# Four graph layers on one core: loops written out, the leaky unit as one activation, and residual features updated in place

## The chip, the cores and the metric

The kernel runs on one core of a Trainium2 chip. A core has five engines with instruction streams of their own: TensorE (PE; its weight loads are shown as PEld), VectorE (DVE), ScalarE (ACT), GpSimd (POOL) and SyncE (SP, which here only starts transfers). They meet at semaphores. The metric is the device time of one execution in microseconds (us), the median of several runs.

## The reference

N = 4096 nodes, F = 128 features, a dense 4096 x 4096 adjacency in fp32. Four residual layers follow one another, and each starts with h = max(layernorm(x), 0):

```python
x = x + (adj.T @ h) / adj.sum(axis=0)                       # layer 0, "message"
x = x + relu((D1 (adj + I) D1 @ h) @ weight)                # layer 1, D = degree ** -0.5
x = x + relu(D2 (adj + I) D2 @ (h @ W.T + b))               # layer 2
u, v = h, v_node_feats                                      # layer 3
for _ in range(3):
    v = mlp(adj @ u, uv weights)                            # mlp: three times leaky_relu(x @ W + b, 0.01)
    u = mlp(adj @ v, vu weights)
x = x + v
```

The last u isn't used, so layer 3 multiplies by the adjacency five times. With the one of layer 0 and the two of layers 1 and 2 that is eight passes p = 0 to 7 over a 64 MB matrix.

## The kernel before

**Tiling.** A pass is cut in four superchunks of 1024 output nodes (SC = 4, WIDE = 1024), numbered G = 4 p + s through the program. In a superchunk k runs over the 32 tiles of 128 source nodes (KT = 32). One step k has one piece of adjacency, 128 x 1024 fp32, 512 KB. The pieces of four k (KEPT) stay in SBUF from pass 1 on, the other 28 are streamed by SP into a ring of seven (`ring`).

**Work of one k, passes 1 to 7.** ACT rounds the piece to fp32r (`hi`, L406), DVE subtracts to get the remainder (`lo`, L610), and PE multiplies h_lo by hi, h_hi by hi and h_hi by lo, two matmuls of 512 columns each (L858, L861, L871), into two PSUM banks, one for each half h = 0, 1 of the superchunk. There are four buffers of hi and four of lo; ACT waits for PE to have used piece n - 4 before it writes hi again, and SP waits for DVE to have read a slot of the ring. Pass 0 multiplies fp32 pieces without the split (L839), and ACT meanwhile sums the rows.

**Tails.** What is done with a finished superchunk stands in the k steps of the next one: `slots` takes (step of half 0, step of half 1, function), and each engine runs its part of the tail right behind its bulk work of that k. The order on each engine is therefore written out by hand. In passes 3 to 7 a tail is an MLP: `biased` on ACT (L475: PSUM plus bias, to `cols`), `leaky` on DVE (L704: max(0.01 v, v), `cols` to `rows`), `layer` on PE (L914, the next weight matrix), three times over, and then `weigh_v` (L930) or, at the very end, `turn_v` (L922), `add_out` on DVE (L712) and a store. In passes 0 to 2 DVE makes x + result in `rows` (`add_message` L634, `add_conv` L668), takes its statistics (`norm_stats` L530), copies `rows` back to `xs` (in `norm_aggr`, L538), aggregates (L541), adds epsilon (L547), and after POOL has made the inverse root (L759) normalises `rows` (`norm_rows` L553). POOL also adds the identity to the diagonal tiles of streamed pieces in passes 1 and 2 (L801).

**Loops.** `whole_program` lays out the superchunks. Some stretches are written out, others are loops (`Fori`) on an engine's own registers. Pass 0 is written out on all engines, passes 1 and 2 on PE and ACT but not on SP and DVE (there superchunks 1 and 2 of a pass are a loop); passes 3 to 6 are, on every engine, two rounds of one outer loop (`ROUNDS = 2`, L224) whose body holds inner loops (L211, L208 on SP) and single superchunks, and pass 7 is a loop of its own (L231). Superchunk 20 ends the first round and superchunk 21 begins the second. After the last superchunk one tail stands alone (`run(None, ...)`).

Of the kernel before, what the change touches and what calls it, by code (L numbers as in the profile page):

```python
# [7 lines left out]
ALU = mybir.AluOpType  # L8
# [33 lines left out]
ROUNDS = 2  # L42


def build(nc, x, adj, adj_t, w_l1, w_l2t, b_l2, mlp_w, mlp_b, out):
    with ExitStack() as ctx:
# [93 lines left out]
        x_kept = sems("x_kept", 2)  # L140
# [8 lines left out]
        pre_ready = [sems(f"pre{i}_ready", 2) for i in (1, 2)]  # L149
        act_ready = [sems(f"act{i}_ready", 2) for i in range(3)]  # L150
# [40 lines left out]
        def whole_program(eng, superchunk, tails, refill, between, last_tail, unrolled=(0,)):  # L191

            def rest(base, p, kind):
                if p in unrolled:  # L200
                    for s in range(1, SC):
                        steps = tails[kind](base + s - 1, s - 1)
                        if s == SC - 1 and refill is not None:
                            steps = joined(steps, refill[kind](base))
                        superchunk(base + s, p, s, steps)
                    return
                if refill is None:
                    with eng.Fori(1, SC) as s:  # L208
                        superchunk(base + s, p, s, tails[kind](base + s - 1, s - 1))
                    return  # L210
                with eng.Fori(1, SC - 1) as s:  # L211
                    superchunk(base + s, p, s, tails[kind](base + s - 1, s - 1))
                superchunk(base + SC - 1, p, SC - 1,
                           joined(tails[kind](base + SC - 2, SC - 2), refill[kind](base)))
# [4 lines left out]
            superchunk(SC, 1, 0, tails["message_end"](SC - 1, SC - 1))  # L219
            rest(SC, 1, "conv1")  # L220
            superchunk(2 * SC, 2, 0, tails["conv1_end"](2 * SC - 1, SC - 1))
            rest(2 * SC, 2, "conv2")
            superchunk(3 * SC, 3, 0, tails["conv2_end"](3 * SC - 1, SC - 1))
            with eng.Fori(0, ROUNDS) as r:  # L224
                base = MLP0 * SC + r * (2 * SC)
                rest(base, 3, "uv")
                superchunk(base + SC, 4, 0, tails["uv_end"](base + SC - 1, SC - 1))
                rest(base + SC, 4, "vu")
                superchunk(base + 2 * SC, 5, 0, tails["vu_end"](base + 2 * SC - 1, SC - 1))
# [752 lines left out]
```

## Time and profile before

| | |
|---|---|
| median of 3 runs | 1627.69 us (1627.24 to 1630.64) |
| the profiled execution | 1627.49 us, its span 1625.7 us |
| PE busy | 1601.0 us, 98% |
| PE weight loads busy | 1331.3 us, 82% |
| DVE busy | 1290.2 us, 79% |
| ACT busy | 1247.6 us, 77% |
| POOL busy | 127.2 us, 8% |
| HBM traffic over the span | 302 GB/s |

The stages on PE: pass 0 to about 240 us, passes 1 and 2 to about 635 us, passes 3 to 7 to 1613.75 us, and then the last tail. PE's busy time is modelled from starts, and matmuls overlap, so 98% alone doesn't say that PE sets the time; the distance from one start to the next does. In a timeline, "x2" means two instructions merged in one line, and the start is that of the first.

### The profile page before, as it was taken

To read this page: it belongs to the slowest core of one execution; us is meant where nothing else is said; L and a number is where in the kernel's file an instruction comes from. 1 tells how busy PE (TensorE), PEld (TensorE's weight loads), DVE (VectorE), ACT (ScalarE), POOL (GpSimd) and SP (SyncE) were. 2 spreads that over 40 slices of the span, in tenths; PEclk is the share of its full clock that TensorE was granted. 3 is DMA by queue.
4 is the path that set the end of the run, shared out by engine and by line. 5 is a ranking of instruction groups with operands and counts; after the bars stand their busy time and mean duration, and the time that the engine had idled before them with its cause. 6 is when DMAs were issued, how large, how long until landed. Compare 5 with 4: busy or idle time off the path is not lost.

```text
span 1625.7 us, 26690 instructions
## 1 busy us (share of the span) xinstructions
PE 1601.0 (98%) x8176; PEld 1331.3 (82%) x8176; DVE 1290.2 (79%) x1650; ACT 1247.6 (77%) x1528; POOL 127.2 (8%) x117
## 2 busy tenths in 40 slices
PE   7999999999999999999999999999999999999998
PEld 7999996888788887877778877778877788877786
DVE  4202139999999999988988889888898888988896
ACT  6766777778787787877887778777787777877775
POOL 2200131120402303000000000000000000000000
PEclk9999999999999999999999999999999999999999
DMA  9998989888888898888888888888888888889994
GB/s 319 354 324 320 323 319 357 309 312 292 279 299 308 302 311 303 313 293 295 310 307 304 295 294 297 308 284 302 289 295 313 297 309 301 295 293 306 320 328 147
DMA packets 142670, 492.76 MB, mean 303 GB/s; under 512 B 15441, under 2 KB 23633, under 8 KB 142561
## 3 DMA queue, kind: packets, MB, share of 16 engines
q1 hardware_dynamic: 134160, 486.86, 86.3%
q10 hardware_dynamic: 7920, 3.93, 0.8%
q8 instruction: 58, 0.95, 0.2%
q0 software_dynamic: 480, 0.59, 0.1%
q14 instruction: 52, 0.42, 0.1%
HBM read 489.23 MB, written 2.10 MB: 302 GB/s over the span
## 4 chain that ended last, share of the span: by engine, by line
PE 73%; DVE 5%; issue 2%; ACT 2%; POOL 1%; DMA 1%; DVEq 0%; ACTq 0%; SPq 0%
PE ps L871 22%; PE ps L858 22%; PE ps L861 22%; PE ps L914 4%; DVE lo L610 3%; PE ps L930 2%; DMA ring<-in_adj_t 1%; ACT hi L406 1%; POOL ring L801 1%; DVE stats L530 1%; DVE rows L553 0%; PE ps L908 0%; PE ps L887 0%; PE ps L894 0%; POOL rstd L759 0%
## 5 line engine op out<-in xcount | busy, mean ns | idle before, releaser
L610 DVE TENSOR_TENSOR lo<-ring,hi 128x1024 fp32r<-128x1024 f32 x784 | 945.0, 1226 | 123.0 <-ACT hi L406 91.0
L406 ACT ACTIVATE hi<-ring 128x1024 fp32r<-128x1024 f32 x784 | 825.0, 1059 | 251.9 <-PE ps L871 222.8
L858 PE MATMUL ps<-hi,h_lo 128*128 128x512 f32 x1792 | 592.9, 412 | 2.8 <-ACT hi L406 2.8
L871 PE MATMUL ps<-lo,h_hi 128*128 128x512 f32 x1792 | 556.7, 392 | 6.2 <-DVE lo L610 5.6
L861 PE MATMUL ps<-hi,h_hi 128*128 128x512 f32 x1792 | 553.4, 390 | 0.0
L858 PEld LDWEIGHTS ps<-hi,h_lo 128*128 128x128 f32 x1792 | 330.1, 188 | 98.6 <-issue 39.8
L871 PEld LDWEIGHTS ps<-lo,h_hi 128*128 128x128 f32 x1792 | 332.8, 188 | 86.6 <-DVE lo L610 18.0
L861 PEld LDWEIGHTS ps<-hi,h_hi 128*128 128x128 f32 x1792 | 336.3, 188 | 73.0
L839 PE MATMUL ps<-kept,ring 128*128 128x129 f32 x2048 | 231.8, 277 | 8.4 <-ACT kept L354 8.4
L839 PEld LDWEIGHTS ps<-kept,ring 128*128 128x128 f32 x2048 | 231.6, 194 | 8.3 <-issue 8.3
L389 ACT ACTIVATE hi<-ring 128x1024 fp32r<-128x1024 f32 x128 | 134.9, 1054 | 67.3 <-DMA ring<-in_adj 63.4
L610 DVE TENSOR_TENSOR lo<-kept,hi 128x1024 fp32r<-128x1024 f32 x112 | 137.1, 1224 | 20.2 <-PE ps L871 9.9
L406 ACT ACTIVATE hi<-kept 128x1024 fp32r<-128x1024 f32 (+1 forms) x112 | 118.8, 1060 | 29.5 <-PE ps L871 28.3
L704 DVE SCALAR_TENSOR_TENSOR rows<-cols 128x512 f32<-128x512 f32 x120 | 82.1, 685 | 6.3 <-ACT cols L475 6.3
L475 ACT ACTIVATE cols<-ps,mb 128x512 f32<-128x512 f32 (+1 forms) x120 | 80.5, 672 | 7.1 <-PE ps L871 4.3
L914 PE MATMUL ps<-rows,mw 128*128 128x512 f32 x160 | 81.4, 592 | 2.1 <-DVE rows L704 2.1
L759 POOL TENSOR_TENSOR rstd<-var_eps,minus_half 128x4 f32<-128x4 f32 x32 | 46.1, 1440 | 378.0 <-DVE var_eps L547 378.0
L801 POOL TENSOR_TENSOR ring<-ring,ident 128x128 f32<-128x128 f32 x56 | 59.3, 1074 | 75.4 <-DMA ring<-in_adj_t 75.1
L617 DVE RECIPROCAL inv_raw<-ps 128x4 f32<-128x4 f32 x8 | 1.4, 177 | 70.6 <-PE ps L839 70.6
L643 DVE TENSOR_REDUCE row_sum<-row_part 128x4 f32<-128x16 f32 x8 | 1.4, 169 | 62.0 <-ACT hi L389 62.0
L561 DVE SCALAR_TENSOR_TENSOR h_lo<-h_next,h_hi 128x512 fp32r<-128x512 f32 x42 | 29.0, 690 | 15.6 <-ACT h_hi L347 15.6
L914 PEld LDWEIGHTS ps<-rows,mw 128*128 128x128 f32 x160 | 29.8, 188 | 10.4 <-DVE rows L704 4.3
(71 smaller groups left out, 463.8 us busy)
## 6 DMA issues: line engine op xcount, KB each, us to landing
ring<-in_adj_t SPq DMA_DIRECT2D x784, 512.0 KB, 5.2
ring<-in_adj SPq DMA_DIRECT2D x128, 512.0 KB, 5.7
kept<-in_adj_t SPq DMA_DIRECT2D x16, 512.0 KB, 7.0
out<-xs ACTq DMA_DIRECT2D x8, 256.0 KB, 4.8
xs<-in_x ACTq DMA_DIRECT2D x7, 256.0 KB, 8.0
xs<-in_x SPq DMA_DIRECT2D x1, 256.0 KB, 3.0
mw<-in_L_gnn_uv_W POOLq DMA_DIRECT2D x3, 64.0 KB, 5.6
mw<-in_L_gnn_vu_W POOLq DMA_DIRECT2D x3, 64.0 KB, 5.4
```

The source lines that it names most:

```text
L389: eng.activation(hi[:, k % HI, :], ring[:, n % RING, :], ACT.Copy, accum_out=row_part[:, k, s:s + 1]).then_inc(row_summed, 1)
L406: eng.activation(hi[:, k % HI, :], piece_source(k, s, G), ACT.Copy).then_inc(hi_ready, 1)
L475: op = eng.activation(cols[:, h, :, :].rearrange("p q f -> p (q f)"), acc(s % 2, h) if i == 0 else tail(h), ACT.Identity, bias=mb[:, b:b + 1])
L610: eng.tensor_tensor(lo[:, k % LO, :], piece_source(k, s, G), hi[:, k % HI, :].bitcast(F32), ALU.subtract).then_inc(lo_ready, 1)
L704: eng.scalar_tensor_tensor(out=rows[:, h, :, :], in0=v, scalar=SLOPE, in1=v, op0=ALU.mult, op1=ALU.max).then_inc(act_ready[i][h], 1)
L759: eng.tensor_tensor(to, var_eps[:, h, :], minus_half[:, 0:TH], ALU.pow)\
L801: eng.tensor_tensor(own, own, ident[:, :], ALU.add).then_inc(diag_added, 1)
L839: op = eng.matmul(nodes(s % 2, j), ring[:, n % RING, j * P:(j + 1) * P], h0[:, k, :], start=k == 0 and j % 2 == 0, stop=k == KT - 1, skip_ ...
L858: eng.matmul(acc(s % 2, h), b[:, k, :], hi[:, k % HI, h * BANK:(h + 1) * BANK], start=first, stop=False)
L861: eng.matmul(acc(s % 2, h), a[:, k, :], hi[:, k % HI, h * BANK:(h + 1) * BANK], start=False, stop=False)
L871: op = eng.matmul(acc(s % 2, h), a[:, k, :], lo[:, k % LO, h * BANK:(h + 1) * BANK], start=False, stop=last)
L914: eng.matmul(tail(h), mw[:, 3 * kind + i, :], rows[:, h, :, :].rearrange("p q f -> p (q f)"), start=True, stop=True).then_inc(lin_done[i - ...
```

## The change

Three edits.

**Loops.** Every engine's program is written out: superchunk for superchunk, with no `Fori` and no register arithmetic. Counts that were register values are constants.

**Leaky unit.** `biased` gives `leaky_relu(x + b)` in one ACT instruction (`ACT.Prelu`, alpha 0.01) from PSUM straight to `rows`; `leaky` on DVE, the semaphores `pre_ready` and one of three `act_ready` are gone, and PE's `layer` waits for ACT.

**Residual in place.** `add_message` and `add_conv` write their sum to `xs`, statistics and normalisation read `xs`, and the copy L538 with its semaphore `x_kept` is gone.

```diff
-        def whole_program(eng, superchunk, tails, refill, between, last_tail, unrolled=(0,)):
+        def whole_program(superchunk, tails, refill, between, last_tail):
...
-            with eng.Fori(0, ROUNDS) as r:
-                base = MLP0 * SC + r * (2 * SC)
-                rest(base, 3, "uv")
...
-            with eng.Fori(1, SC) as s:
-                superchunk(base + s, 7, s, tails["last"](base + s - 1, s - 1))
-            run(None, tails["last"](base + SC - 1, SC - 1))
+            for p, kind, end in ((1, "conv1", "message_end"), (2, "conv2", "conv1_end"), (3, "uv", "conv2_end"),
+                                 (4, "vu", "uv_end"), (5, "uv", "vu_end"), (6, "vu", "uv_end"), (7, "last", "vu_end")):
+                base = p * SC
+                superchunk(base, p, 0, tails[end](base - 1, SC - 1))
+                rest(base, p, kind)
+            run(None, tails["last"](8 * SC - 1, SC - 1))
...
-                    op = eng.activation(cols[:, h, :, :].rearrange("p q f -> p (q f)"),
-                                        acc(s % 2, h) if i == 0 else tail(h), ACT.Identity, bias=mb[:, b:b + 1])
-                    op.then_inc(acc_copied if i == 0 else pre_ready[i - 1][h], 1)
+                    op = eng.activation(rows[:, h, :, :].rearrange("p q f -> p (q f)"),
+                                        acc(s % 2, h) if i == 0 else tail(h), ACT.Prelu, bias=mb[:, b:b + 1],
+                                        alpha=SLOPE)
+                    op.then_inc(acc_copied if i == 0 else act_ready[i - 1][h], 1)
...
-                if t0 is not None:
-                    eng.tensor_scalar(xs[:, bass.ds(t0, TH), :], rows[:, h, :, :], 1.0, None, ALU.mult)\
-                       .then_inc(x_kept[h], 1)
...
-                    op = eng.scalar_tensor_tensor(out=rows[:, h, q, :], in0=nodes(s % 2, h * TH + q, 0, P),
+                    op = eng.scalar_tensor_tensor(out=xt, in0=nodes(s % 2, h * TH + q, 0, P),
...
-                eng.tensor_tensor(rows[:, h, :, :], cols[:, h, :, :], xs[:, bass.ds(tile0(G, s, h), TH), :], ALU.add)\
-                   .then_inc(x_updated[h], 1)
+                xt = xs[:, bass.ds(tile0(G, s, h), TH), :]
+                eng.tensor_tensor(xt, cols[:, h, :, :], xt, ALU.add).then_inc(x_updated[h], 1)
...
-                norm_stats(h, norm_turn(G), rows[:, h, :, :])
+                norm_stats(h, norm_turn(G), xs[:, bass.ds(tile0(G, s, h), TH), :])
...
-                    eng.wait_ge(x_kept[h], G + 1)
...
-            def leaky(i):
-                def step(h, G, s):
...
-                    v = cols[:, h, :, :]
-                    eng.scalar_tensor_tensor(out=rows[:, h, :, :], in0=v, scalar=SLOPE, in1=v,
-                                             op0=ALU.mult, op1=ALU.max).then_inc(act_ready[i][h], 1)
...
-                    eng.wait_ge(act_ready[i - 1][h], mlp_turn(G) + 1)
+                    if i == 1:
+                        eng.wait_ge(acc_copied, copies(G, h))
+                    else:
+                        eng.wait_ge(act_ready[i - 2][h], mlp_turn(G) + 1)
```

The order of the instructions on ACT where the first round of the outer loop ends (superchunk 20) and the next superchunk starts. Before, with the branch of L224:

```order
746 L406 ACTIVATE hi<-ring 128x1024
747 L405 REGISTER_ALU
748 L406 ACTIVATE hi<-kept 128x1024
749 L224 REGISTER_ALU
750 L224 COMPARE_AND_BRANCH
751 L231 UNCONDITIONAL_BRANCH
```

The same engine after, at such a place between two superchunks and on into the first MLP steps of the next:

```order
546 L381 ACTIVATE hi<-ring 128x1024 x7
547 L381 ACTIVATE hi<-kept 128x1024
548 L381 ACTIVATE hi<-ring 128x1024 x4
549 L450 ACTIVATE rows<-ps,mb 128x512
550 L381 ACTIVATE hi<-ring 128x1024 x2
551 L450 ACTIVATE rows<-ps,mb 128x512
```

Branch and register instructions are gone and the rounding of the next superchunk follows directly; the activation of the MLP stands where it stood and writes `rows`.

DVE in the MLP tail of pass 7, from the superchunk's fourth k on, before:

```order
1240 L610 TENSOR_TENSOR lo<-ring,hi 128x1024
1241 L700 ISA
1242 L704 SCALAR_TENSOR_TENSOR rows<-cols 128x512
1243 L606 REGISTER_ALU
1244 L609 REGISTER_ALU
1245 L610 TENSOR_TENSOR lo<-ring,hi 128x1024
```

DVE in pass 7 after:

```order
605 L582 TENSOR_TENSOR lo<-ring,hi 128x1024 x7
606 L582 TENSOR_TENSOR lo<-kept,hi 128x1024
607 L582 TENSOR_TENSOR lo<-ring,hi 128x1024 x7
608 L582 TENSOR_TENSOR lo<-kept,hi 128x1024
609 L582 TENSOR_TENSOR lo<-ring,hi 128x1024 x6
610 L671 TENSOR_TENSOR xs<-ps,xs 128x512
```

Nothing but the last step of the tail, `add_out`, is left between DVE's subtractions there.

DVE in a tail of pass 1, half 1, before (k = 16 to 18):

```order
246 L530 BN_STATS stats<-rows 128x6 x4
247 L606 REGISTER_ALU
248 L609 REGISTER_ALU
249 L610 TENSOR_TENSOR lo<-ring,hi 128x1024
250 L538 TENSOR_SCALAR xs<-rows 128x512
251 L541 BN_AGGR mean_var<-stats 128x2 x4
252 L547 TENSOR_SCALAR var_eps<-mean_var 128x4
253 L674 TENSOR_TENSOR cols<-ps,bl 128x512
```

The same place after:

```order
186 L641 TENSOR_TENSOR xs<-cols,xs 128x512
187 L582 TENSOR_TENSOR lo<-ring,hi 128x1024
188 L506 BN_STATS stats<-xs 128x6 x4
189 L582 TENSOR_TENSOR lo<-ring,hi 128x1024
190 L513 BN_AGGR mean_var<-stats 128x2 x4
191 L519 TENSOR_SCALAR var_eps<-mean_var 128x4
192 L646 TENSOR_TENSOR cols<-ps,bl 128x512
```

The copy between the subtraction and the aggregation is gone, the sum goes to `xs`, and the rest keeps its order.

## Rows read from the trace of the kernel before

**Rows 1.** Page, part 1: engine, busy us (share) xinstructions

```profile
PE 1601.0 (98%) x8176; PEld 1331.3 (82%) x8176; DVE 1290.2 (79%) x1650; ACT 1247.6 (77%) x1528; POOL 127.2 (8%) x117
```

**Rows 2.** Waits, 640 to 1000 us: total us, times, longest us

```profile
ACT hi L406 <- PE ps L871: 72.9, 199, 0.7
...
PEld ps L858 <- issue: 13.5, 56, 0.2
```

**Rows 3.** Timeline of PE, one k apart: start us, us

```profile
902.65 0.62 PE L858 MATMUL ps<-hi,h_lo 128*128 128x512 f32 x2
...
904.02 0.61 PE L858 MATMUL ps<-hi,h_lo 128*128 128x512 f32 x2
```

**Rows 4.** Chain that ended last, two superchunks' first MLP layer: start us, us

```profile
740.07 0.86 PE ps L914 x2
...
789.03 0.86 PE ps L914 x2
```

**Rows 5.** By stretch: PE, PEld, DVE, ACT, POOL busy; granted clock, DMA share, GB/s

```profile
50.00:100.00 50.00, 50.00 (x450) 50.00 (x449) 9.08 (x44) 33.03 (x59) 2.04 (x2) 1.00 0.94 339
...
750.00:800.00 50.00, 50.00 (x221) 39.84 (x220) 43.38 (x42) 40.02 (x43) 0.00 (x0) 1.00 0.87 300
```

**Rows 6.** Timeline around 1075 us, where the second round of the loop begins

```profile
1073.80 3.90 ACT L406 ACTIVATE hi<-ring 128x1024 fp32r<-128x1024 f32 x4 [3.51 <-PE ps L871]
1074.02 0.61 PE L871 MATMUL ps<-lo,h_hi 128*128 128x512 f32 x2
...
1077.46 0.72 PE L858 MATMUL ps<-hi,h_lo 128*128 128x512 f32 x2 [2.83 <-ACT hi L406]
```

**Rows 7.** Waits, whole span: PE's weight loads for nothing visible, and for DVE

```profile
PEld ps L858 <- issue: 39.8, 153, 3.2
PEld ps L871 <- DVE lo L610: 18.0, 36, 1.2
```

**Rows 8.** DMA queues, 240 to 640 us: packets, MB, share of 16 engines

```profile
q8 instruction: 14, 0.23, 0.2%
```

**Rows 9.** The same, 640 to 1000 us, inside the first round

```profile
q8 instruction: 10, 0.16, 0.2%
```

**Rows 10.** Groups of instructions by line and shape: busy us, mean ns, idle before

```profile
L406 ACT ACTIVATE hi<-ring 128x1024 fp32r<-128x1024 f32 x784 | 825.0, 1059 | 251.9 <-PE ps L871 222.8 <-POOL ring L801 21.0 <-issue 2.8
...
L475 ACT ACTIVATE cols<-ps,mb 128x512 f32<-128x512 f32 x98 | 65.8, 672 | 7.1 <-PE ps L871 4.3 <-PE ps L914 2.8
...
L538 DVE TENSOR_SCALAR xs<-rows 128x512 f32<-128x512 f32 x16 | 6.7, 420 | 0.1
...
L341 ACT ACT_TABLE_LOAD x1 | 1.3, 1283 | 0.7 <-PEq L973 0.7
```

**Rows 11.** Timeline of the last tail, half 0, one layer

```profile
1616.42 0.69 ACT L475 ACTIVATE cols<-ps,mb 128x512 f32<-128x512 f32 x1 [1.36 <-PE ps L914]
1617.14 0.69 DVE L704 SCALAR_TENSOR_TENSOR rows<-cols 128x512 f32<-128x512 f32 x1 [1.34 <-ACT cols L475]
...
1617.88 1.99 PE L914 MATMUL ps<-rows,mw 128*128 128x512 f32 x4 [0.65 <-DVE rows L704]
...
1619.05 0.69 ACT L475 ACTIVATE cols<-ps,mb 128x512 f32<-128x512 f32 x1 [1.08 <-PE ps L914]
```

**Rows 12.** Timeline of DVE and PE in superchunk 5, half 1's tail

```profile
316.70 0.42 DVE L538 TENSOR_SCALAR xs<-rows 128x512 f32 x1
317.04 0.37 DVE L541 BATCH_NORM_AGGREGATE mean_var<-stats 128x2 f32<-128x6 f32 x4
...
318.40 0.61 PE L861 MATMUL ps<-hi,h_hi 128*128 128x512 f32 x2
319.47 0.73 PE L871 MATMUL ps<-lo,h_hi 128*128 128x512 f32 x2 [0.45 <-DVE lo L610]
```

**Rows 13.** Timeline of PE, an early and the last of ten delayed bursts

```profile
259.99 0.74 PE L871 MATMUL ps<-lo,h_hi 128*128 128x512 f32 x2 [0.41 <-DVE lo L610]
...
662.32 0.66 PE L894 MATMUL ps<-ident,rows 128*128 128x128 f32 x4
```

More of the change, by code:

```diff
@@ L41 @@
 MLP0 = 3
-ROUNDS = 2
+LAST = 7
 def build(nc, x, adj, adj_t, w_l1, w_l2t, b_l2, mlp_w, mlp_b, out):
@@ L148, in build @@
         lin_done = [sems(f"lin{i}_done", 2) for i in (1, 2)]
-        pre_ready = [sems(f"pre{i}_ready", 2) for i in (1, 2)]
-        act_ready = [sems(f"act{i}_ready", 2) for i in range(3)]
+        act_ready = [sems(f"act{i}_ready", 2) for i in (1, 2)]
         v_turned = sems("v_turned", 2)
@@ L189, in joined @@
             return {k: first.get(k, []) + second.get(k, []) for k in first.keys() | second.keys()}
-        def whole_program(eng, superchunk, tails, refill, between, last_tail, unrolled=(0,)):
+        def whole_program(superchunk, tails, refill, between, last_tail):
+            nothing = lambda base: {}
             def rest(base, p, kind):
[L200 to L207, printed above, removed]
-                    with eng.Fori(1, SC) as s:
[L209 to L214, printed above, removed]
+                for s in range(1, SC):
+                    steps = tails[kind](base + s - 1, s - 1)
+                    if s == SC - 1:
+                        steps = joined(steps, refill.get(kind, nothing)(base))
+                    superchunk(base + s, p, s, steps)
             superchunk(0, 0, 0, tails["start0"])
@@ L311, in superchunk @@
                     if k in KEPT:
-                        if p == 1 and isinstance(s, int):
+                        if p == 1 and s == 0:
                             eng.wait_ge(pieces_used, FIRST)
@@ L400, in bulk @@
                         eng.wait_ge(kept_landed[s * len(KEPT) + KEPT.index(k)], 16)
-                    if isinstance(G, int) and n < FIRST + HI:
+                    if n < FIRST + HI:
                         eng.wait_ge(row_summed, n - HI + 1)
@@ L542, in norm_aggr @@
                 op.then_inc(aggr_done[h], 1)
-                if not (isinstance(o, int) and o == 0):
+                if o > 0:
                     eng.wait_ge(rstd_ready[h], o)
@@ L606, in bulk @@
                     eng.wait_ge(hi_ready, n - FIRST + 1)
-                    if not (isinstance(G, int) and n < FIRST + LO):
+                    if n >= FIRST + LO:
                         eng.wait_ge(pieces_used, n - LO + 1)
@@ L715, in mlp @@
             def mlp(*more):
-                return lambda G, s: slots([(4, 6, leaky(0)), (10, 12, leaky(1)), (16, 18, leaky(2)), *more], G, s)
+                return lambda G, s: slots([*more], G, s)
             def message(direct, *more):
@@ L743, in weights_here @@
                 eng.wait_ge(w_landed, 16 * WEIGHT_LOADS)
-            whole_program(eng, superchunk, tails, refill, weights_here, lambda: None)
+            whole_program(superchunk, tails, refill, weights_here, lambda: None)
         @block.gpsimd
@@ L782, in inv_root_degrees @@
                    .then_inc(deg_pow_ready, 1)
-            with eng.Fori(0, SC - 2) as G:
+            for G in range(SC - 2):
                 for h in range(2):
@@ L952, in weights_here @@
                 eng.wait_ge(w_landed, 16 * WEIGHT_LOADS)
-            nothing = dict.fromkeys(("message", "conv1", "conv2", "uv", "vu"), lambda base: {})
-            whole_program(eng, superchunk, tails, nothing,
-                          weights_here, lambda: None, unrolled=(0, 1, 2))
+            whole_program(superchunk, tails, {}, weights_here, lambda: None)
 _INS = ["x", "adj", "L1_gnn_weight", "L2_gnn_W", "L2_gnn_b"] + [
```

38 lines of the change are left out of this document (11 added, 27 removed).

## The prediction, made before the changed kernel ran

> **What bounds the kernel now.** I read the busy shares first, then the waits by stage, then PE's timeline. PE is busy 98% of the span and DVE and ACT under 80% [rows 1]. That alone proves little, since PE's busy time is modelled, so the waits of the long MLP stage (passes 3 to 7, from 635 us) come next: there ACT waits for PE, DVE waits for ACT, and PE and its weight loads show no wait for another engine worth counting, only issue gaps of at most 0.2 us [rows 2]. The timeline confirms it: one k, six matmuls, takes 904.02 - 902.65 = 1.37 us, 0.23 us for each, one right behind the other [rows 3]. A whole superchunk of that stage takes 789.03 - 740.07 = 48.96 us [rows 4]: 32 k of 1.36 us are 43.5, and the tail's own matmuls make the other 5.4. The same 48.96 stands between all superchunks of the first round. The clock is granted in full (1.00) in every stretch of 50 us up to 1600 [rows 5], which is the upper of TensorE's two levels, 2.4 GHz, so nothing is to be had there either. For most of the run, then, work taken from DVE is worth nothing. The change can only gain where PE stands still, and I looked for those places: (a) the seam of the two rounds at 1075 us, the one place in its stage where PE is idle for more than 0.3 us [rows 6]; (b) passes 1 and 2, where DVE does the layer norms as well and is late with `lo` now and then [rows 7]; (c) the last tail, after 1613.75 us, where nothing runs beside it.
>
> **Written out loops.** At the seam PE's last matmul group starts at 1074.02 and lasts two starts of 0.23, so the next was due at 1074.47; it starts at 1077.46 [rows 6]. That is 2.99 us lost. ACT had been idle 3.51 us just before, its first new `hi` was done at 1074.9, and PE itself was another 2.5 us late: each engine had its own pause, at the place where its program jumps back by half a pass and more. The inner loops jump back one superchunk and show nothing of the kind: 48.96 us again. With the jump gone there is no reason for the pause, PE's next operand is ready as at any other seam between superchunks, and the gain is 3.0 us. Register instructions also go from all engines; PE is back to back with them, so I take nothing. What is added is a longer program to be fetched. The trace has both cases: 14 packets on the larger instruction queue in 400 us where PE and ACT are written out [rows 8], 10 in 360 us where everything is a loop [rows 9]. Code is fetched over and over today, at 0.03 packets per us either way, and with 0.2% of the DMA time. And all 39.8 us that PE's weight loads wait for nothing visible [rows 7] are gaps behind fp32 matmuls of the MLP (13.5 of them in the 360 us of [rows 2]) and the seam; none lies in passes 1 and 2, which PE runs as straight code. So the price is nothing, with the bounds under the rivals.
>
> The Trainium skill, page "Runtime: NRT & Kernel Launch", section "Instruction fetch mechanics", says that straight code is prefetched while it runs, and that a taken branch outside the small window of fetched pages has to wait for its page. By that rule the seam's pause goes altogether; the trace agrees, with 2.99 us at the far jump and no gap at the near ones.
>
> **The leaky unit.** 120 instructions leave DVE and none is added to ACT, where `biased` stays one instruction of 512 columns from PSUM, 672 ns [rows 10]. In passes 3 to 7 this hides under PE's 48.96 us and gives nothing. In the last tail it is on the path. There half 0 goes ACT 1616.42, DVE 1617.14, PE 1617.88, ACT 1619.05 [rows 11], 2.63 us a layer. Without DVE the step from ACT to PE shrinks from 1.46 to about 0.73, so a layer is 0.73 + 1.17 = 1.90 us. Half 1 follows half 0 by 0.86 us, as long as PE takes for a layer, and 2 x 0.86 = 1.72 is below 1.90, so PE isn't what is late next; half 1 keeps its distance. Three layers give 3 x 0.73 = 2.2 us. No row shows ACT's parametric function. Its nearest rows are the same instruction with the identity, 672 ns, which I take, and the one of twice the columns, L406 at about 1060, which would cost 3 x 0.39 = 1.2 us here; from below, dropping nothing makes it faster than 672 ns. Bounds of this term: 1.0 to 2.3 us.
>
> The Trainium skill, page "ScalarE: Activation LUTs", section "Rules for kernel authors", would have such max and multiply work on VectorE, not ScalarE. By that rule the change would be a loss. Here ACT makes the pass from PSUM already, for the bias, so the function adds no instruction to it; by the rows DVE's 0.73 us a layer is saved, and I go by them.
>
> **Residual in place.** 24 copies leave DVE, 16 of them at 420 ns [rows 10], the others a little longer. Six lie in pass 0, where DVE is busy 9 of 50 us and PE all of them [rows 5], and are worth nothing. The other 18 lie in superchunks 4 to 12. From the copy's start to the next instruction's it is 317.04 - 316.70 = 0.34 us [rows 12], so 6 us of DVE time go. How much reaches PE? Right after such a copy PE's matmul on `lo` starts 1.07 us behind the one before it, where 0.45 would do: 0.62 lost [rows 12]. PE's timeline from 240 to 664 us has ten bursts of such gaps behind a copy (one of the first at 259.99, the last at 662.32 us [rows 13]), and each can give back the smaller of its gap and 0.34: that sums to 3.1 us. All that PE's weight loads wait for late `lo` is 18.0 us in 36 waits [rows 7], part of it hidden under matmuls; from start to start of the matmuls, all gaps of passes 1 and 2 make 11 us. The lower bound is zero, where the loss is set by POOL's diagonal adds or by ACT instead, which the copy doesn't touch. I take 2.3, nearer to the upper end since DVE works without a pause from the copy to the gap in the rows that I followed.
>
> **The sum.** 3.0 + 2.2 + 2.3 = 7.5 us off the profiled execution's 1627.49 is 1620.0. The span was 1625.7, so 1.8 us lie around it, unchanged. The median, 1627.69, is 0.2 above that execution, so it makes no difference. **1620.0 us**, 0.46% faster.
>
> **Rivals.**
> (A) The seam's pause isn't the jump but something that comes at that point anyway (buffers between passes). For it: ACT's idle time is put down to PE. Against: the other pass seams of the round show 48.96 us. Then 1623.0.
> (B) Slower: straight code starves an engine. Instruction packets arrive beside a load stream that takes 87% of the DMA time [rows 5], and in passes 3 to 7 the programs of SP and DVE are now streamed too. For it: 3.0 us is what one late fetch costs at the seam. Price: the larger queue has 10 packets in 360 us [rows 9], some 27 in passes 3 to 7, so at 0.28 us a packet the whole gain of 7.5 is gone, and at 1 us each the time is 1620 + 27 = 1647. It decides where a packet is asked for less than its landing time before it is needed. Against: PE's straight code in passes 1 and 2 shows no such gap.
> (C) The parametric function isn't in the table that is loaded, and each change between it and the copy of L406 costs a load of 1.28 us [rows 10]. Six switches there and back make 15.4 us in a superchunk of 49 where ACT has 10 to spare [rows 5], 5 us over, times 20: 1720. The program as built holds one load, so it would have to happen otherwise.
> (D) The DVE relief counts for more, since a late `lo` also moves ACT, the ring and the next loads. All 11 us of PE's gaps in passes 1 and 2 gone: 1627.5 - 3.0 - 2.2 - 11 = 1611.
> (E) The parametric function doesn't do what it says and works as another. The time would be that of the forecast.
>
> **How the numbers follow.** Forecast with E 0.79, within 1617.5 to 1623 by the bounds of its terms; A 0.07; B 0.06, of which half stays within 0.2% of before; C 0.02; D 0.06. What a measurement of this kernel can tell from no change is about 0.2%, 3.3 us, so "faster" means below 1624.4: forecast, A and D give 0.90, from which I take 0.01 for unfavourable sums of the lower bounds. Same 0.05, slower 0.06. The range 1617.0 to 1623.5 leaves out D, C and most of B and some of the forecast's own edge.
>
> **What would show it.** Right: no gap near the start of superchunk 21, and 48.96 us throughout passes 3 to 7; the leaky unit at about 670 ns; 1.9 us from layer to layer in the last tail; fewer weight-load waits for `lo` than 18 us. Wrong: issue gaps over 0.3 us on PE at even distances (B), an activation of over 700 ns or table loads (C), gaps in passes 1 and 2 of the same sum (lower bound of the third term).

## The result, and the profile after

The changed kernel takes 1614.0 us (1613.37 to 1614.46, 4 runs) against 1628.4 before on the same chip (4 runs too, one more than in the table of the first profile): ratio 0.991, 95% interval 0.9892 to 0.9927. The forecast was 1620.0, with a range of 1617.0 to 1623.5. The sign was right, but 14.4 us came where 7.5 were expected, and the time lies 3.0 us below the low end of the range.

The page of the changed kernel, busy time and instructions of each engine (before: [rows 1]), the larger instruction queue (packets, MB, share), and two groups by line (busy us, mean ns | idle before):

```profile
PE 1596.0 (99%) x8176; PEld 1332.1 (83%) x8176; DVE 1227.3 (76%) x1506; ACT 1248.8 (77%) x1528; POOL 124.8 (8%) x117
...
q8 instruction: 64, 1.05, 0.3%
...
L817 PEld LDWEIGHTS ps<-hi,h_lo 128*128 128x128 f32 x1792 | 330.3, 188 | 95.1 <-issue 36.5
...
L450 ACT ACTIVATE rows<-ps,mb 128x512 f32<-128x512 f32 x120 | 80.4, 671 | 5.7 <-PE ps L830 4.4
```

And of the waits over the whole span (total us, times, longest us), the one for DVE's `lo` (before: [rows 7]):

```profile
PEld ps L830 <- DVE lo L582: 10.2, 24, 0.7
```

DVE has 144 instructions and 63 us less, PE's weight loads wait for a late `lo` 10.2 us where it was 18.0, ACT is as busy as it was, and the parametric function takes 671 ns where the identity took 672 [rows 10].

The chain that ended last, first MLP layer of superchunks 20 and 21 (start us, us), where the pause was [rows 6]:

```profile
1025.07 0.86 PE ps L876 x2
...
1074.03 0.86 PE ps L876 x2
```

The same two before:

```profile
1033.83 0.86 PE ps L914 x2
...
1085.91 0.86 PE ps L914 x2
```

They are now 48.96 us apart; before it was 52.08 there and 48.96 between the superchunks on either side, as in [rows 4]. The pause is gone: 3.1 us.

The last tail, half 0, timeline (before: [rows 11]):

```profile
1603.81 0.69 ACT L450 ACTIVATE rows<-ps,mb 128x512 f32<-128x512 f32 x1 [0.64 <-PE ps L876]
...
1605.72 0.69 ACT L450 ACTIVATE rows<-ps,mb 128x512 f32<-128x512 f32 x1 [0.36 <-PE ps L876]
```

A layer now takes 1605.72 - 1603.81 = 1.91 us, as forecast (1.90), in place of 2.63, and from the first activation of half 0 to its transposes 4.55 us are left of 6.73: 2.2 us.

So in these two traces two of three terms are exact, and what is missing lies ahead of pass 3. In PE's timelines I took the start of each superchunk's first matmul. The table has the length of superchunks 4 to 12 in us, for these two kernels and for those of the next section (one profiled execution each):

```
superchunk             4      5      6      7      8      9      10     11     12     start of 4
before                 49.90  49.60  49.71  50.97  48.54  48.56  48.45  49.62  47.56  239.88
after                  48.47  48.31  48.38  50.35  48.53  47.46  47.50  48.89  47.29  238.85
e1_unrolled_only       48.81  48.92  48.95  51.10  48.54  47.91  47.96  49.54  47.27  239.26
e3_unrolled_noleaky    49.53  48.82  48.93  51.09  48.55  48.01  47.96  49.54  47.27  239.21
e2_unrolled_inplace    49.37  48.34  48.38  50.19  48.47  47.46  47.50  49.03  47.29  238.99
e6_copy_later          50.06  48.49  48.96  51.03  48.51  47.61  47.81  49.48  47.26  239.75
e4_rounds_out          49.58  49.60  49.71  50.96  48.58  48.34  48.76  49.63  47.57  239.15
f1_sp_p12_out          50.26  49.31  49.41  50.99  48.61  48.33  48.74  49.53  47.57  239.12
f2_dve_p12_out         49.47  48.87  48.94  50.95  48.58  47.78  47.97  49.67  47.29  239.87
g1_waits_swapped       49.48  49.31  49.13  51.47  48.59  48.15  48.29  50.01  47.29  239.17
j1_bulk_only_loops     49.92  49.02  49.14  50.96  48.57  48.29  48.26  49.68  47.30  239.94
f4_copy_twice          50.29  49.39  49.87  51.49  49.20  48.44  49.00  50.56  47.89  239.03
a_again                49.61  48.34  48.38  50.32  48.50  47.46  47.50  48.87  47.29  238.48
e8_all_identity        49.56  48.34  48.38  50.30  48.52  47.46  47.50  49.00  47.29  239.43
k1_norm_on_act         48.00  48.35  48.38  50.56  48.38  47.46  47.52  49.04  47.26  239.23
```

From before to after, passes 1 and 2 (superchunks 4 to 11) and superchunk 12 lose 7.7 us and the start of superchunk 4 comes 1.0 us earlier. How far can a single trace be trusted? Three groups of kernels run the same program in these superchunks: before and `e4_rounds_out`; `e1_unrolled_only` and `e3_unrolled_noleaky`; after, `a_again` and `e8_all_identity`. In each group superchunks 5, 6, 9 and 10 together repeat to 0.1 us (196.3 and 196.4, 193.7 and 193.7, 191.7 three times), and one alone to 0.1 us, but in the first group to 0.3. Superchunk 4 and its start don't repeat: the three traces of the changed program come to the start of superchunk 5 at 287.3, 288.1 and 289.0 us. So 1 us or more of what the first two rows differ by there can be chance.

### The profile page after: what moved, and what is told of

The parts are those of the page before. It is cut to its first block, busy times and chain, and to the rows that moved or that the text cites. A ratio compares the mean times of both kernels' runs of the same rounds, so it can differ in the third digit from the quotient of the medians.

```text
span 1611.6 us, 22627 instructions
## 1 busy us (share of the span) xinstructions
PE 1596.0 (99%) x8176; PEld 1332.1 (83%) x8176; DVE 1227.3 (76%) x1506; ACT 1248.8 (77%) x1528; POOL 124.8 (8%) x117
## 4 chain that ended last, share of the span: by engine, by line
PE 80%; DVE 3%; issue 1%; DMA 1%; POOL 0%; ACT 0%; DVEq 0%
PE ps L830 24%; PE ps L817 24%; PE ps L820 24%; PE ps L876 4%; PE ps L892 2%; DVE lo L582 2%; DMA ring<-in_adj_t 1%; POOL ring L760 0%; PE ps L846 0%; PE ps L867 0%; PE ps L860 0%; PE ps L853 0%; DVE rows L525 0%; DVE stats L506 0%; DVE h_lo L533 0%
## 5 line engine op out<-in xcount | busy, mean ns | idle before, releaser
L817 PEld LDWEIGHTS ps<-hi,h_lo 128*128 128x128 f32 x1792 | 330.3, 188 | 95.1 <-issue 36.5
L830 PEld LDWEIGHTS ps<-lo,h_hi 128*128 128x128 f32 x1792 | 333.9, 188 | 79.3 <-DVE lo L582 10.2
L381 ACT ACTIVATE hi<-kept 128x1024 fp32r<-128x1024 f32 x112 | 118.8, 1061 | 19.5 <-PE ps L830 17.9
L450 ACT ACTIVATE rows<-ps,mb 128x512 f32<-128x512 f32 x120 | 80.4, 671 | 5.7 <-PE ps L830 4.4
L525 DVE TENSOR_SCALAR rows<-xs,mean_var,rstd 128x128 f32<-128x128 f32 x104 | 30.6, 356 | 10.7 <-POOL rstd L718 7.1
```

Source lines behind the costliest of these rows:

```text
L381: eng.activation(hi[:, k % HI, :], piece_source(k, s, G), ACT.Copy).then_inc(hi_ready, 1)
L450: op = eng.activation(rows[:, h, :, :].rearrange("p q f -> p (q f)"), acc(s % 2, h) if i == 0 else tail(h), ACT.Prelu, bias=mb[:, b:b + 1] ...
L817: eng.matmul(acc(s % 2, h), b[:, k, :], hi[:, k % HI, h * BANK:(h + 1) * BANK], start=first, stop=False)
L830: op = eng.matmul(acc(s % 2, h), a[:, k, :], lo[:, k % LO, h * BANK:(h + 1) * BANK], start=False, stop=last)
```

## Experiments

**First four: each edit by itself.** My theory was that the copy is worth more than its own time, because DVE's epsilon step (L547 before) releases POOL's inverse root and the diagonal adds queued behind it (L801), and these release ACT. The rival: DVE's and SP's own loops in passes 1 and 2 cost PE time that the prediction took as nothing.

`e1_unrolled_only`:

```diff
-            with eng.Fori(0, ROUNDS) as r:
...
+            for p, kind, end in ((1, "conv1", "message_end"), (2, "conv2", "conv1_end"), (3, "uv", "conv2_end"),
...
-            with eng.Fori(0, SC - 2) as G:
+            for G in range(SC - 2):
```

That is `whole_program` as in the changed kernel, on all engines, while `leaky` and the copy stay.

> The kernel before with every engine's program written out; leaky unit on VectorE and the copy of the residual stay. The changed kernel gained 14 us where 7.5 were forecast, and 8.8 of them by the end of pass 2 instead of 2.3. Theory 1 (the copy is worth more than its own time, since VectorE's epsilon step releases GpSimd's diagonal adds, which release ScalarE): only the pause between the two rounds goes, 3 us, about 1625; PE's excess in passes 1 and 2 stays as before. Rival (loops on VectorE and SyncE in passes 1 and 2 cost PE the missing 6.5 us): about 1618.5.

Measured: 1619.97 us (4 runs) against 1628.6, ratio 0.9944 (0.9928 to 0.9961). Written out loops alone give 8.7 us where 3.0 were forecast. In the table superchunks 5, 6, 9 and 10 lose 2.6 us, exactly the four that were loops on DVE and SP; 7, 8 and 11, always written out, lose nothing (0.05 more). The rest of the trace's 7.7 us is 3.1 at the pause, 1.7 in superchunk 4 and its start (which vary by as much on their own), 0.3 in superchunk 12.

`e2_unrolled_inplace`, e1 and

```diff
-                eng.tensor_tensor(rows[:, h, :, :], cols[:, h, :, :], xs[:, bass.ds(tile0(G, s, h), TH), :], ALU.add)\
-                   .then_inc(x_updated[h], 1)
+                xt = xs[:, bass.ds(tile0(G, s, h), TH), :]
+                eng.tensor_tensor(xt, cols[:, h, :, :], xt, ALU.add).then_inc(x_updated[h], 1)
...
-                    eng.tensor_scalar(xs[:, bass.ds(t0, TH), :], rows[:, h, :, :], 1.0, None, ALU.mult)\
-                       .then_inc(x_kept[h], 1)
```

The rest of the edit (`add_message`, statistics and normalisation on `xs`) is that of the changed kernel.

> All programs written out and the residual updated in place; the leaky unit stays as two instructions. Theory 1: 3 us of the pause and 7 to 8.5 us in passes 1 and 2, about 1616 to 1617. Rival (loops on VectorE): the step from the run with written out loops alone is only 2 to 3 us.

Measured: 1616.21 us, 3.8 below e1. In superchunks 5 to 12 it is 3.5 us. That is neither the 7 of my theory nor the 2.3 of the prediction.

`e3_unrolled_noleaky`, e1 and

```diff
-                    op = eng.activation(cols[:, h, :, :].rearrange("p q f -> p (q f)"),
+                    op = eng.activation(rows[:, h, :, :].rearrange("p q f -> p (q f)"),
                                         acc(s % 2, h) if i == 0 else tail(h), ACT.Identity, bias=mb[:, b:b + 1])
```

DVE's `leaky` is gone too, and PE's `layer` waits for ACT, so this kernel leaves the leaky unit out of the computation.

> All programs written out, the copy stays, and ScalarE's bias step writes the operand of the next layer itself; the leaky unit is left out of the computation (bias only). All theories: against the run with written out loops alone 2.2 us less, all of it in the last tail, which falls from 2.63 to 1.9 us a layer, and nothing in passes 3 to 7, where the distance of superchunks stays 48.96 us.

Measured: 1618.29 us, 1.7 below e1. The superchunks of passes 3 to 7 keep 48.96 us, and the last tail goes from 6.7 to 4.6 us.

`e8_all_identity`, the changed kernel with

```diff
-                                        acc(s % 2, h) if i == 0 else tail(h), ACT.Prelu, bias=mb[:, b:b + 1],
-                                        alpha=SLOPE)
+                                        acc(s % 2, h) if i == 0 else tail(h), ACT.Identity, bias=mb[:, b:b + 1])
```

> The changed kernel with the identity in place of the parametric function, so the leaky unit is left out of the computation. If the parametric function costs ScalarE what the identity does: within 0.5 us of the changed kernel, 1614, and the activation takes 672 ns in both. If the function is dearer: shorter by three times the difference, in the last tail.

Measured: 1614.73 us, 0.7 above the changed kernel, with the same tail (a layer in 1.90 us) and its activations at 671 ns; in its trace the difference is in superchunk 4 and its start. The function costs what the identity does. This kernel leaves the leaky unit out as well.

**Which loop, and what of it.** `f1_sp_p12_out` and `f2_dve_p12_out` write out passes 1 and 2 on one engine each (DVE's line; SP's call gets the same last argument):

```diff
-            whole_program(eng, superchunk, tails, refill, weights_here, lambda: None)
+            whole_program(eng, superchunk, tails, refill, weights_here, lambda: None, unrolled=(0, 1, 2))
```

> The kernel before with SyncE alone written out in passes 1 and 2; all its other loops stay, VectorE's too. With everything written out, superchunks 5, 6, 9 and 10, the ones that were loops on VectorE and SyncE, each became 0.5 to 0.8 us shorter, 2.6 us in all. If the register forms of SyncE's transfers are the cause (pieces asked for later, so GpSimd's diagonal adds later): these four shrink as much here, from 49.60, 49.71, 48.56 and 48.45 us to about 48.9, 48.95, 47.9 and 47.95. If it is VectorE's loop: nothing here, 1628.

> The kernel before with VectorE alone written out in passes 1 and 2, SyncE still looping there. If VectorE's register arithmetic (some two register instructions before each subtraction) holds it back: superchunks 5, 6, 9 and 10 shrink by the 2.6 us, to about 1626. If it is SyncE's loop: nothing here, 1628.

Measured: 1629.14 us with SP written out, ratio 1.0002 (0.9992 to 1.0011); 1625.77 with DVE, ratio 0.9983 (0.9973 to 0.9993). PE's timeline, first matmul of superchunk 6 and of superchunk 7, before:

```profile
339.38 0.61 PE L858 MATMUL ps<-hi,h_lo 128*128 128x512 f32 x2
...
389.09 0.62 PE L858 MATMUL ps<-hi,h_lo 128*128 128x512 f32 x2
```

The same in `f2_dve_p12_out`:

```profile
338.21 0.62 PE L858 MATMUL ps<-hi,h_lo 128*128 128x512 f32 x2
...
387.15 0.62 PE L858 MATMUL ps<-hi,h_lo 128*128 128x512 f32 x2
```

49.71 us become 48.94. Over superchunks 5, 6, 9 and 10 DVE alone gives 2.8 us; SP alone 0.6 in superchunks 5 and 6, while 9 and 10 are as in `e4_rounds_out`, which has SP's loops, and nothing in the timed runs. It is DVE's loop, all but that 0.6 us at most.

**Where in the loop.** DVE's durations are the same in both forms. What differs is how long after the end of `hi` its `lo` starts. Timeline before, in superchunk 5:

```profile
310.60 1.08 ACT L406 ACTIVATE hi<-kept 128x1024 fp32r<-128x1024 f32 x1
...
311.92 1.23 DVE L610 TENSOR_TENSOR lo<-kept,hi 128x1024 fp32r<-128x1024 f32 x1 [0.49 <-ACT hi L406]
```

and after:

```profile
307.50 1.07 ACT L381 ACTIVATE hi<-kept 128x1024 fp32r<-128x1024 f32 x1
...
308.60 1.23 DVE L582 TENSOR_TENSOR lo<-kept,hi 128x1024 fp32r<-128x1024 f32 x1 [0.37 <-ACT hi L381]
```

The `hi` ends at 310.60 + 1.08 = 311.68, so its `lo` starts 0.24 us later; after, 308.60 - 308.57 = 0.03. From 700 to 1000 us, where all counts are registers before, the starts that wait for a `hi` come 0.12 us after its end for pieces of the ring (32 of 33 starts, one at 0.25) and 0.24 for kept pieces (8); in the changed kernel 52 such starts all have 0.03. DVE's program with the semaphores each instruction waits for shows why; before, in the loop:

```
237 L609 REGISTER_ALU [waits hi_ready]
238 L610 TENSOR_TENSOR lo<-ring,hi 128x1024 [waits pieces_used]
```

A count that is a register value has to be made by a register instruction, and the wait that was written first (hi_ready, the one that comes last) ends up on that instruction, ahead of the subtraction. DVE waits for `hi` before it has made the second count and reached the subtraction. A kept piece has one more instruction in between, for its address. Written out, the order is the other way round without anyone asking for it: `pieces_used` stands on a wait of its own, ahead, and the subtraction itself waits for hi_ready. `g1_waits_swapped` keeps all loops and writes hi_ready last:

```diff
-                    eng.wait_ge(hi_ready, n - FIRST + 1)
                     if not (isinstance(G, int) and n < FIRST + LO):
                         eng.wait_ge(pieces_used, n - LO + 1)
+                    eng.wait_ge(hi_ready, n - FIRST + 1)
```

> The kernel before, all loops kept, with the two waits ahead of VectorE's subtraction in the other order. In the loops the wait on hi_ready stands on a register instruction, and only then is the count for pieces_used made and the subtraction dispatched; swapped, the register instruction takes pieces_used, which has long come, and the subtraction itself waits for hi_ready. Theory 2 (that dispatch behind the wait is what VectorE's loops cost PE in passes 1 and 2): from the end of a hi to the start of its lo 0.03 us in place of 0.12 to 0.24, and superchunks 5, 6, 9 and 10 fall to near the 48.87, 48.94, 47.78 and 47.97 us of the kernel with VectorE written out; about 1626, the pause between the rounds staying. Rival (the loop's cost lies in the number of register instructions or in fetching): 49.6, 49.7, 48.6 and 48.5 us as before.

Measured: 1628.7 us against 1627.5, ratio 1.0009 (0.9999 to 1.0018): no gain. In the looped superchunks the starts fell to 0.03 us for pieces of the ring and 0.15 for kept ones, and the four lost 1.4 us together, but the written out 7 and 11 gained 0.9. The cause is the same in reverse: in written out code the swap puts hi_ready on the wait of its own and `pieces_used` on the subtraction. A kept piece early in superchunk 7, timeline before:

```profile
395.70 1.06 ACT L406 ACTIVATE hi<-kept 128x1024 fp32r<-128x1024 f32 x1 [0.18 <-PE ps L871]
396.79 1.23 DVE L610 TENSOR_TENSOR lo<-kept,hi 128x1024 fp32r<-128x1024 f32 x1 [1.04 <-ACT hi L406]
```

and with the waits swapped:

```profile
393.70 1.06 ACT L406 ACTIVATE hi<-kept 128x1024 fp32r<-128x1024 f32 x1 [0.18 <-PE ps L870]
394.86 1.23 DVE L609 TENSOR_TENSOR lo<-kept,hi 128x1024 fp32r<-128x1024 f32 x1 [1.04 <-ACT hi L406]
```

0.03 us became 0.10, and the same in every such start of superchunks 7 and 11. `j1_bulk_only_loops` swaps in the looped superchunks alone:

```diff
-                    eng.wait_ge(hi_ready, n - FIRST + 1)
+                    if isinstance(n, int):
+                        eng.wait_ge(hi_ready, n - FIRST + 1)
...
+                    if not isinstance(n, int):
+                        eng.wait_ge(hi_ready, n - FIRST + 1)
```

> The kernel before, with the waits ahead of VectorE's subtraction swapped in the looped superchunks alone (5, 6, 9, 10 and passes 3 to 7), not in the written out ones, where the swap in all of them had made superchunks 7 and 11 0.4 to 0.5 us longer. Theory 2: 5, 6, 9 and 10 together 1.4 us shorter than before as there, 7 and 11 as before (50.97, 49.62), so about 1.5 us less at the end of pass 2. If the swap gave nothing of its own: the sum from superchunk 4 to 12 stays at 395.3 us.

Measured: 1625.51 us against 1628.58, ratio 0.9982 (0.9973 to 0.9992). Superchunks 5, 6, 9 and 10 lose 1.6 us, 7 and 11 keep 50.96 and 49.68, and superchunks 4 to 12 together take 1.8 us less. Timeline of this kernel, the same piece:

```profile
310.31 1.07 ACT L406 ACTIVATE hi<-kept 128x1024 fp32r<-128x1024 f32 x1
...
311.53 1.23 DVE L612 TENSOR_TENSOR lo<-kept,hi 128x1024 fp32r<-128x1024 f32 x1 [0.49 <-ACT hi L406]
```

Here it is still 0.15 us, while pieces of the ring have 0.03: hi_ready now stands on the instruction that makes the kept piece's address. So by the traces the place of the wait accounts for 1.6 of the 2.8 us that DVE's loops cost; the rest is unsettled between such addresses and the waits of the other steps (L668 in the loop waits on an instruction ahead of it as well). I haven't taken them apart. The timed runs can't split them: 0.9982 here and 0.9983 with the loops written out, and this kernel has the swap in passes 3 to 7 as well.

**The pause.** `e4_rounds_out`:

```diff
-            with eng.Fori(0, ROUNDS) as r:
+            for r in range(ROUNDS):
```

> The kernel before with only the outer loop of two rounds written out, its inner loops kept. If the 3 us pause is the far jump: it goes, superchunk 21 follows at 48.96 us, and the time falls by 3.0 us to about 1625.5. If it belongs to that point of the data flow or to the loops inside: the gap stays.

Measured: 1623.71 us against 1628.35, ratio 0.9972 (0.9961 to 0.9982). Superchunk 21 follows superchunk 20 at 48.96 us. So the jump of the outer loop is the cause, and rival A is out. The two DMA queues named instruction show it too. From 1069 to 1079 us before (packets, MB, share of 16 engines):

```profile
q8 instruction: 3, 0.05, 2.0%
q14 instruction: 4, 0.03, 0.9%
```

All five traces with the jump have two or three packets and four there; `e4_rounds_out` has none. Which engine waits for which packet isn't in the trace.

The gain is 4.6 us (2.9 to 6.4 by the interval), not 3.0: the pause has no fixed length. Over the five traces that have it (before, f1, f2, g1, j1), it is 3.1, 5.9, 2.6, 3.4 and 4.7 us. The one of 5.9, in `f1_sp_p12_out`, timeline:

```profile
1074.15 3.89 ACT L406 ACTIVATE hi<-ring 128x1024 fp32r<-128x1024 f32 x4 [4.77 <-PE ps L871]
...
1077.79 0.50 PEld L858 LDWEIGHTS ps<-hi,h_lo 128*128 128x128 f32 x2 [4.50 <-issue]
```

Part of it comes after PE has started again. The stretch 1078 to 1080 us of that trace (PE, PEld, DVE, ACT, POOL busy; granted clock, DMA share, GB/s), and the same stretch before:

```profile
1078.00:1080.00 2.00, 2.00 (x5) 1.63 (x6) 2.00 (x3) 0.62 (x2) 0.00 (x0) 0.50 0.67 193
...
1078.00:1080.00 2.00, 2.00 (x10) 1.64 (x9) 1.61 (x2) 1.13 (x2) 0.00 (x0) 1.00 0.90 287
```

The granted clock is 0.50, the lower of the two levels (1.2 GHz), and five matmuls are under way where it was ten. Split at PE's first matmul of superchunk 21, the five pauses are 2.99 + 0.13, 4.25 + 1.63, 2.50 + 0.13, 3.22 + 0.14 and 2.92 + 1.75 us. The second part is 0.13 or 0.14 where the clock stays at 1.00 and 1.63 and 1.75 where it falls (f1 and j1). PE had stood still 4.09 and 2.76 us before these two falls, but also 3.06 and 2.83 us (g1 and before) without one. The falls are the only ones in all the traces ahead of the last tail. The timed runs fit: of 62 executions of the kernel before, 29 have a mean granted clock of 0.997 or 0.998, and of 58 of kernels with the rounds written out none is below 0.999; the seven at 0.997 take 1629.7 us on average, the 13 at 1.000 take 1626.3. That the missing clock lies at the pause there too isn't shown, since they have no trace.

**What a copy is worth.** `e6_copy_later` leaves DVE the same work, in another order (on top of e1):

```diff
-                if t0 is not None:
-                    eng.tensor_scalar(xs[:, bass.ds(t0, TH), :], rows[:, h, :, :], 1.0, None, ALU.mult)\
-                       .then_inc(x_kept[h], 1)
...
                 eng.tensor_scalar(var_eps[:, h, :], mean_var[:, h, :, 1], LN_EPS, None, ALU.add)\
                    .then_inc(var_ready[h], 1)
+                if t0 is not None:
+                    eng.tensor_scalar(xs[:, bass.ds(t0, TH), :], rows[:, h, :, :], 1.0, None, ALU.mult)\
+                       .then_inc(x_kept[h], 1)
```

> All programs written out, with the copy of the residual kept but put behind the epsilon step, so that VectorE has the same work and GpSimd's inverse root, with the diagonal adds queued behind it, is released 0.34 us earlier. In-place updating took 3.4 us out of superchunks 5 to 11 where the copies can give 0.34 us each. If GpSimd's queue is the lever: at least half of that 3.4 us comes back here, against the run with written out loops alone (48.92, 48.95, 51.10, 48.54, 47.91, 47.96, 49.54 us). If VectorE's own time is: less than 0.8 us.

Measured: 1620.72 us, which the timed runs can't tell from e1 (ratios to before 0.9953, 0.9936 to 0.9969, and 0.9944). In the traces the superchunks from 5 to 11 are 1.0 us shorter together, where e1 and e3 agree to 0.02, mostly in 5 and 9, the ones with POOL's adds split around the inverse root. It lies between the two expectations, nearer to the one against my theory: POOL's queue is a part, under a third of 3.5 us. `f4_copy_twice` adds a copy to a scratch tile (on top of e1):

```diff
+                if t0 is not None:
+                    eng.tensor_scalar(scratch[:, h, :, :], rows[:, h, :, :], 1.0, None, ALU.mult)
```

> All programs written out and the copy of the residual made twice, the first time to a scratch tile. Slope of PE's time in VectorE's: in superchunks 5 to 11 taking the copy out gave 3.4 us, with 14 copies of 0.34 us there, 0.7 of each. If every tail is bound by VectorE: another 3.4 to 4.8 us on top of the 1620 of written out loops alone, 1624. If only some bursts are: less than half of it, under 1622.

Measured: 1626.79 us, 6.8 above e1 (on another chip; the span of the trace is 6.9 longer). Superchunks 5 to 12 have sixteen copies, 5.4 us at 0.34, and grow by 5.7 us (superchunk 4, with two more, by 1.5). In sum the added DVE time comes out on PE one for one, and every superchunk grows, by 0.4 to 1.0 us for its two copies. PE's timeline in half 1 of superchunk 6, in e1:

```profile
365.13 0.61 PE L839 MATMUL ps<-hi,h_hi 128*128 128x512 f32 x2
365.83 0.73 PE L849 MATMUL ps<-lo,h_hi 128*128 128x512 f32 x2
```

and with the copy made twice:

```profile
366.86 0.61 PE L842 MATMUL ps<-hi,h_hi 128*128 128x512 f32 x2
368.49 0.72 PE L852 MATMUL ps<-lo,h_hi 128*128 128x512 f32 x2 [1.02 <-DVE lo L591]
```

From start to start 0.70 us became 1.63. That is 0.93 more, which half 1's own extra copy of 0.34 can't make, and no gap has appeared in half 0: the delay of half 0's copy comes out here. Taking the same sixteen out (e2) had given 3.5 of the 5.4: there some superchunks reach the length of their matmuls (in every kernel without the copy superchunk 9 takes 47.46 us and superchunk 5 from 48.31 to 48.35, with no gap on PE over 0.15 us) and can't follow further.

**Trying for more.** On the base of e2, `i1_refill` moves refills out of the burst, and `i2_pool` one diagonal add ahead of the inverse root:

```diff
-REFILL = (8, 12, 16, 20, 24, 30)
+REFILL = (8, 12, 22, 24, 26, 30)
```

```diff
-                    first = {0: len(diagonal(s)), 1: TH}.get(s, 0)
+                    first = {0: len(diagonal(s)), 1: TH + 1}.get(s, 0)
```

> Written out, in place, leaky unit on VectorE (1616.2 in its own run), with the refills of h_hi and h_lo in the last superchunk of a pass moved from k = 16 and 20 out of the layer norms' burst to 22 and 24 (24 to 26). Theory (VectorE is late in the burst of k 15 to 20): superchunks 7 and 11 fall from 50.19 and 49.03 us by 0.6 to 1.2 us each, about 1614.5. Rival (the refill is hidden there): no change.

> The same base, with GpSimd adding the identity to one more diagonal piece (k = 12) ahead of the inverse root of half 0 in superchunks 5 and 9. If ScalarE's wait of 3.2 us for that piece delays PE: up to 0.5 us less in each. If it only shifts the wait to the normalised rows: no change or 0.3 us more.

Measured: 1616.47 and 1616.85 us against e2's 1616.21, no change in either. Superchunks 7 and 11 are 50.39 and 48.90 with the moved refills (50.19 and 49.03): the place of the refills isn't what holds them. Superchunks 5 and 9, which the second edit was aimed at, had already reached the length of their matmuls. `k1_norm_on_act` takes work from DVE in superchunk 4, on top of the changed kernel; DVE makes `row_scale` = rstd * degree factor and `row_bias` = -mean * row_scale, and ACT applies them:

```diff
-                weigh_rows(HALVES - 2 + h, rows[:, h, :, :])
+                eng.wait_ge(normed[h], norm_turn(G) + 1)
+                for q in range(TH):
+                    op = eng.activation(rows[:, h, q, :], xs[:, tile0(G, s, h) + q, :], ACT.Relu,
+                                        bias=row_bias[:, h, q:q + 1], scale=row_scale[:, h, q:q + 1])
```

> The changed kernel with the two layer norms in superchunk 4 applied by ScalarE (scale and bias per row in the activation that weighs the rows anyway), while VectorE makes only the scale and the bias: some 0.4 us a half in place of 1.03. Superchunk 4 is the one that stays furthest over its matmuls, about 48.5 to 49.6 us against 43.8. If VectorE's total sets it: 1.2 us shorter and about 1612.8 against 1614. If the arrival of the pieces does: no change.

> The changed kernel itself, on the chip of the other two: 1614 us, superchunks as in its first trace, with superchunk 4 anywhere from 48.5 to 49.6 us as in the runs of its relatives.

Measured on one chip: 1612.98 us (1612.21 to 1614.08) and, for the changed kernel again, 1614.23 (1613.99 to 1615.62). Superchunk 4 takes 48.00 us against 49.61. DVE's groups by line from 239 to 290 us, costliest first, in the changed kernel again:

```profile
L582 DVE TENSOR_TENSOR lo<-ring,hi 128x1024 fp32r<-128x1024 f32 x31 | 37.3, 1227 | 2.0 <-ACT hi L381 1.7
```

and with the norm on ACT:

```profile
L590 DVE TENSOR_TENSOR lo<-ring,hi 128x1024 fp32r<-128x1024 f32 x32 | 38.7, 1239 | 4.8 <-ACT hi L384 4.7
```

With its norms gone DVE waits 4.7 us for ACT where it waited 1.7. The gain is of the forecast size, 1.2 us, but the runs of the two overlap by 0.1 us, and superchunk 4 alone varies by 1.1 us; I call it likely, not shown. It is the fastest of all the kernels here.

## Why the prediction was wrong, and what of it held

**What bounds the kernel.** Right for passes 3 to 7. PE's 48.96 us stand in every kernel of this study for superchunks 13 to 28 but at the pause, and 48.11 for 29 and 30, with the leaky units on DVE or off it. That nothing is to be had from the clock, since it is granted in full, held for the one trace that was read; in two of five traces with the jump the clock fell right behind it.

**Written out loops: 3.0 forecast, 8.7 measured.** This term is off by 5.7 us and by itself puts the time outside the range. The failing step is "PE is back to back with them, so I take nothing". It looked at the register instructions of PE alone. On DVE in passes 1 and 2, the engine that I had named late myself in (b), they sit between a wait and the work behind it; that costs 2.8 us, of which the place of the wait makes 1.6. The start lag of 0.24 us stood in the trace of before, between the rows of ACT and DVE, and I had read neither it nor the waits in the order. The pause was also under-sized, since it was read from one execution: 3.1 in that one, 2.6 to 5.9 over five, 4.6 in the timed comparison, and the fall of the clock, 1.5 to 1.6 us more where it comes, was not in the sum at all. What is left, 1 us or so, lies in superchunk 4 and its start, which vary by as much from run to run; its cause is open.

**The leaky unit: 2.2 forecast, 2.2 in the trace** (1.7 between the medians of e1 and e3). 671 ns, 1.91 us a layer, and no effect in passes 3 to 7: right in each step. The Trainium skill's rule in "ScalarE: Activation LUTs", section "Rules for kernel authors", taken for this case, would have had a loss. The section gives its reason for bf16, and the data here are fp32; the runs don't agree with the rule for this operation, by 671 ns against 672 with the identity and 0.72 us a layer saved.

**In place: 2.3 forecast, 3.8 measured**, 3.5 of it in superchunks 5 to 12. The mechanism was right, and the term under-sized. The step was to let each gap give back "the smaller of its gap and 0.34", burst by burst, which capped it at 3.1, and then to take less. A copy in half 0 makes DVE late in half 1, so it counts without a gap behind it. The doubled copy shows the slope: 5.4 us more of DVE in superchunks 5 to 12, 5.7 us more of PE. The lower bound of zero, "where the loss is set by POOL's diagonal adds", was too cautious: by e6 POOL's part is about 1.0 us, and a copy works through it as well.

**Rivals.** A fell with e4. B: in passes 3 to 7, where the lengths are 48.96 us to the end of superchunk 28, no packet of straight code cost anything, with 64 packets on the larger instruction queue over the whole span, 58 before; PE's weight loads wait 36.5 us for nothing visible where it was 39.8 [rows 7]. C: one table load, 671 ns. D was the nearest, 1611, for half a reason: a late `lo` did count for more, but most of what was missing came from the loops. E couldn't have shown in the time. The low end of the range doesn't come out of its terms: the upper bounds in the text, 3.0, 2.3 and 3.1 us, give 1619.1, not 1617.5. And the loops' term had no bound above at all, although DVE's register instructions were in view.

## What to carry to other kernels

For an edit that goes over all engines, price it on each engine that is late somewhere, not on the one that sets the end; a fifth of a microsecond between "ready" and "started" is a term when an engine is as full as DVE in passes 1 and 2, busy 367 of 390 us from 240 to 630 us. In a loop over registers, write the wait that comes last as the last one ahead of the instruction, and look in the program where it landed: with constant counts the same order of writing was the worse one here. Where an engine is near its limit through a whole stage, price what is added to it or taken from it at its full time, down to the length of the next bound, and not at the gap that follows it.

## What the runs showed of the hardware

The pause at a jump back over several superchunks took from 2.6 to 5.9 us in five executions, on an otherwise repeating timeline, and jumps over one superchunk took none. In all twelve traces of kernels with the rounds written out superchunk 21 follows at 48.96 us. Behind the pause the granted clock stayed at 1.00 in three of the five executions and fell to 0.50 in two, which cost 1.63 and 1.75 us in place of 0.13. DVE started 0.03 us after its `hi` where the subtraction itself waited for it, 0.10 behind a wait of its own, 0.12 behind a register instruction and 0.24 with an address to be made as well. The parametric activation with a bias per row from PSUM took 671 ns for 512 columns, the identity 672.
